# The order of TensorE's work in the slots of a quantised attention, and the engine that takes its results

**Trace summary.** One profiled execution on the slowest core, in us unless ns is written; L12 is line 12 of the kernel. 1 busy time (PEld: TensorE's weight loads), 2 busy tenths in 40 slices (PEclk: granted clock), 3 DMA queues, 4 the chain that ended last, 5 costly groups with the idle time before them and its releaser, 6 DMA issues. The chain is left out here.

```text
span 1103.4 us, 26282 instructions; the slowest of 8 cores (1097.5 to 1103.4 us)
## 1 busy us (share of the span) xinstructions
PE 934.0 (85%) x10617; PEld 501.9 (45%) x10618; DVE 879.1 (80%) x1173; ACT 746.6 (68%) x1284; POOL 629.1 (57%) x771
## 2 busy tenths in 40 slices
PE   5599999975559999999999999999998576499954
PEld 2479999963213333343333343333333244155522
DVE  2579999979898999999999999999973444388745
ACT  3258888876217888888888888888888321076943
POOL 3366666640117888888888888888889820011100
PEclk9789999986659999999999999999999768599975
DMA  7436767539800333312333213333000593500000
GB/s 206 117 77 132 160 145 149 131 94 133 109 18 2 47 46 47 43 21 31 47 46 47 31 17 46 47 47 46 2 2 2 127 134 84 133 1 2 1 1 10
DMA packets 48734, 71.26 MB, mean 65 GB/s; under 512 B 7740, under 2 KB 43146, under 8 KB 47058
## 3 DMA queue, kind: packets, MB, share of 16 engines
q1 hardware_dynamic: 48614, 69.59, 34.3%
HBM read 52.21 MB, written 17.36 MB: 63 GB/s over the span
## 5 line engine op out<-in xcount | busy, mean ns | idle before, releaser
L1154 ACT ACTIVATE v_raw<-PS 126x512 f32<-126x512 f32 (+1 forms) x832 | 444.9, 587 | 130.0 <-PE PS L1094 92.8
L1185 DVE TENSOR_REDUCE mx_a<-PS 128x1 f32<-128x992 f32 x416 | 482.0, 1188 | 29.5 <-PE PS L1065 24.8
L1046 POOL TENSOR_SCALAR v_raw<-v_raw 126x1024 f16<-126x1024 f32 (+1 forms) x416 | 429.6, 1033 | 90.6 <-ACT v_raw L1154 75.2
L1113 PE MATMUL PS<-v_raw,ones_a 126*32 126x256 f32 x3264 | 263.7, 392 | 1.4 <-POOL v_raw L1046 0.4
L573 PE MATMUL PS<-wkv_parts,ctx_parts 128*128 128x256 f16 (+1 forms) x1224 | 162.2, 275 | 13.6 <-DVEq L633 13.6
L573 PEld LDWEIGHTS PS<-wkv_parts,ctx_parts 128*128 128x128 f16 (+1 forms) x1224 | 118.5, 99 | 29.3 <-issue 14.1
L1116 PE MATMUL PS<-v_raw,v 128*16 128x256 f16 x1632 | 122.4, 275 | 0.0
L1113 PEld LDWEIGHTS PS<-v_raw,ones_a 126*32 126x32 f32 x3264 | 68.4, 108 | 118.2 <-POOL v_raw L1046 82.6
L1094 PE MATMUL PS<-v_raw 51*128 51x256 f16 x1020 | 100.7, 274 | 12.4 <-ACT v_raw L1154 11.9
L1065 PE MATMUL PS<-v_raw 51*128 51x496 f16 x520 | 100.3, 383 | 4.0 <-DVE mx_a L1185 3.9
L619 POOL TENSOR_TENSOR v<-v 126x512 f16<-126x512 f32 x51 | 59.1, 1159 | 71.6 <-ACT v L713 71.6
(11 more groups left out here) (330 smaller groups left out, 1171.1 us busy)
## 6 DMA issues: line engine op xcount, KB each, us to landing
v<-in_ctxT_dram SPq DMA_DIRECT2D x50, 252.0 KB, 3.6
d_k<-v SPq DMA_DIRECT2D x32, 378.0 KB, 6.4
v_raw<-d_k SPq DMA_DIRECT2D x30, 200.8 KB
v_raw<-d_k SPq DMA_DIRECT2D x30, 199.4 KB
K_a<-d_k SPq DMA_DIRECT2D x18, 200.8 KB
K_a<-d_k SPq DMA_DIRECT2D x18, 199.4 KB
K_a<-d_k SPq DMA_DIRECT2D x3, 800.5 KB
d_k<-k1p SPq DMA_DIRECT2D x2, 800.5 KB
```

The lines of the kernel that those rows point to most:

```text
L1046: g.tensor_scalar(p[0:KT, k % RE, xs, :], e[0:KT, k % RE, xs, :], 1.0, SHIFT, ALU.mult, ALU.add).then_inc(rounded, 1)
L1113: pe.matmul(out(x, 2 * HD), ones[0:r, :], e[0:r, k % RE, x, :], start=(g == 0), stop=False, **where(x))
L1154: a.activation(e[0:KT, k % RE, 2 * h:2 * h + js, :].rearrange("p x t -> p (x t)"), self.PS[0:KT, (2 * k + h) % E_BANKS, 0:js * T], ACT.Exp ...
L1185: v.tensor_reduce(mx[:, n % 2, t, c:c + 1], banks[:, :, 0:CW], AX.XY, ALU.max).then_inc(ring_taken, 1)
```

**Timings so far.**

| | before |
|---|---|
| median of 3 runs | 1107.61 us (1105.79 to 1111.74) |
| the profiled execution, its own time | 1105.52 us |
| its span, slowest core | 1103.4 us |
| PE busy over the span | 934.0 us (85%) |
| DVE busy | 879.1 us (80%) |
| ACT busy | 746.6 us (68%) |
| POOL busy | 629.1 us (57%) |
| in the stretch 500 to 600 us: PE, DVE, ACT, POOL busy | 96.81, 92.82, 83.29, 83.37 us |
| granted TensorE clock in that stretch | 1.00 |
| the 16 gathers (ACT, L1145), first and last start | 365.9 us and 864.3 us, 0.390 us each |
| the 16 fold copies (DVE, L1180) | 0.225 us each, and 19.0 us of idle time of DVE before them, waiting for the fold products |

**Task.**

```python
def _fq_unsigned(x, axis):
    s = jnp.maximum(jnp.max(x, axis=axis, keepdims=True) / 255.0, 1e-08)
    q = jnp.clip(jnp.round(x / s), 0.0, 255.0) * s
    return x + jax.lax.stop_gradient(q - x)

# first attention: 16 heads of 16, 256 queries, 1601 keys and values per core's batch element
q = _fq_sym(jnp.transpose(q * scale, (0, 2, 1, 3)), axis=-1)
k = _fq_sym(jnp.transpose(k, (0, 2, 1, 3)), axis=-1)
v = _fq_sym(jnp.transpose(v, (0, 2, 1, 3)), axis=2)
attn = jnp.einsum('bhqd,bhkd->bhqk', q, k)
attn = jax.nn.softmax(attn.astype(jnp.float32), axis=-1)
attn = _fq_unsigned(attn, axis=-1)
out = jnp.einsum('bhqk,bhkd->bhqd', attn, v)

# the whole
x = x + jnp.tanh(g_xattn[0]) * first_attention(_layernorm(x), ctx)
x = x + jnp.tanh(g_ffn[0]) * first_ffn(_layernorm(x))
x = x + jnp.tanh(g_xattn[1]) * second_attention(_layernorm(x), ctx)
x = x + jnp.tanh(g_ffn[1]) * second_ffn(_layernorm(x))
```

**Patch.** Inside a slot TensorE's order becomes scores, sums, first ring place, value products, other ring places; it was scores, first ring place, sums, value products, other places. The sums wait for the exponents, the value products for the rounding. The products of each slot are made three slots later without exception, those of slots 0 to 3 too. The gather of the head before moves in ScalarE's program from behind slot 3 to between the two exponents of slot 2. The fold moves from slot 5 to slot 8, and ScalarE copies its result where VectorE did, with a semaphore of its own. In a slot with a turn two ring places stand between sums and values.

```diff
--- before.py
+++ after.py
@@ -920,7 +920,7 @@
         CW = -(-max(sh.HKEYS) // (CHUNKS * 16)) * 16
         NM = NT * CHUNKS
         SLOTS, RE = 2, self.RE
-        SPLIT_AT, FIRST_PLACES, FOLD_AT = 20, 1, 5
+        SPLIT_AT, FOLD_AT = 20, 8
         LAG, TURN, AHEAD = 3, NSL - 3, 8
         assert CW <= BANK and NM == NSL
         SHIFTED = math.log(255.0)
@@ -940,7 +940,7 @@
 
         def av_slot(g):
 
-            return max(g + LAG, LAG + 2 + g // 2)
+            return g + LAG
         assert max(av_slot(g) for g in range(NSL)) == NSL + LAG - 1
 
         pieces = [("piece", n, j) for n in range(HEADS) for j in range(NM)]
@@ -961,6 +961,8 @@
         maxima_turned = [ring.index(("turn", n, 0)) + 1 for n in range(HEADS)]
         folded = [ring.index(("fold", n, 0)) + 1 for n in range(HEADS)]
 
+        taken_to = [sum(kind != "fold" for kind, _, _ in ring[:i + 1]) for i in range(len(ring))]
+
         with ExitStack() as ctx:
             Qm, Qe, e, p = self.Qm0, self.Qe0, self.e0, self.p0
             ones = self.sb(ctx, "ones" + tag, [P, 2 * HD])
@@ -972,7 +974,7 @@
             ld_q = self.q0_loaded
             qe_loaded, init, m_found = self.qe0_loaded, S("init"), S("m_found")
             m_zeroed = S("m_zeroed")
-            ring_full, ring_taken, m_split = (S(n) for n in ("ring_full", "ring_taken", "m_split"))
+            ring_full, ring_taken, fold_taken, m_split = (S(n) for n in ("ring_full", "ring_taken", "fold_taken", "m_split"))
             scores_e, exp_done, rounded, av_done = (S(n) for n in ("scores_e", "exp_done", "rounded", "av_done"))
             gathered = S("gathered")
             block = ctx.enter_context(nc.Block())
@@ -1050,8 +1052,10 @@
             def _(pe):
                 def ring_place(i):
                     kind, n, j = ring[i]
-                    if i >= SLOTS:
-                        pe.wait_ge(ring_taken, i + 1 - SLOTS)
+                    if i >= SLOTS and ring[i - SLOTS][0] == "fold":
+                        pe.wait_ge(fold_taken, ring[i - SLOTS][1] + 1)
+                    elif i >= SLOTS:
+                        pe.wait_ge(ring_taken, taken_to[i - SLOTS])
                     banks = pair(i)
                     if kind == "piece":
 
@@ -1086,7 +1090,7 @@
 
                     k = n * NSL + g
                     if g == 0:
-                        pe.wait_ge(ring_taken, maxima_turned[n])
+                        pe.wait_ge(ring_taken, taken_to[maxima_turned[n] - 1])
                     if k >= 1:
                         pe.wait_ge(exp_done, 2 * k - 1)
                     tiles = tiles_of(g)
@@ -1097,24 +1101,32 @@
                         if lt == tiles[-1][2]:
                             ins.then_inc(scores_e, 1)
 
-                def av(n, g):
+                def av_out(x, rows):
+                    return O[32 * x:32 * x + rows, :]
+
+                def av_at(x):
+                    return dict(tile_position=(0, 32 * x), skip_group_check=True)
+
+                def av_sums(n, g):
 
                     k = n * NSL + g
-                    pe.wait_ge(rounded, k + 1)
+                    pe.wait_ge(exp_done, 2 * k + 2)
                     if k == 0:
                         pe.wait_ge(init, INITS)
                         pe.wait_ge(self.v_sums_loaded, 16)
                     if g == 0 and n >= 1:
                         pe.wait_ge(gathered, n)
-                    out = lambda x, rows: O[32 * x:32 * x + rows, :]
-                    where = lambda x: dict(tile_position=(0, 32 * x), skip_group_check=True)
                     for h, j, lt in tiles_of(g):
                         x, r = HALVES * h + j, tile_rows(h, lt)
-                        pe.matmul(out(x, 2 * HD), ones[0:r, :], e[0:r, k % RE, x, :], start=(g == 0), stop=False, **where(x))
+                        pe.matmul(av_out(x, 2 * HD), ones[0:r, :], e[0:r, k % RE, x, :], start=(g == 0), stop=False, **av_at(x))
+
+                def av_values(n, g):
+                    k = n * NSL + g
+                    pe.wait_ge(rounded, k + 1)
                     for h, j, lt in tiles_of(g):
                         x = HALVES * h + j
-                        last = pe.matmul(out(x, HD), self.v0[:, h * HT + lt, n * HD:(n + 1) * HD], p[:, k % RE, x, :],
-                                         start=False, stop=(lt == last_of(j)), **where(x))
+                        last = pe.matmul(av_out(x, HD), self.v0[:, h * HT + lt, n * HD:(n + 1) * HD], p[:, k % RE, x, :],
+                                         start=False, stop=(lt == last_of(j)), **av_at(x))
                     last.then_inc(av_done, 1)
 
                 for i in range(BEFORE):
@@ -1125,14 +1137,15 @@
                         e_group(n, g)
                     elif g == 0:
                         self.turn_weights(pe, M_BANK)
-                    for i in places[:FIRST_PLACES]:
+                    due = [(m, x) for m in (n, n - 1) if 0 <= m < HEADS for x in range(NSL) if av_slot(x) == g + (n - m) * NSL]
+                    for m, x in due:
+                        av_sums(m, x)
+                    first = 2 if any(ring[i][0] == "turn" for i in places) else 1
+                    for i in places[:first]:
                         ring_place(i)
-                    for x in range(NSL):
-                        if n < HEADS and av_slot(x) == g:
-                            av(n, x)
-                        if 1 <= n <= HEADS and av_slot(x) == g + NSL:
-                            av(n - 1, x)
-                    for i in places[FIRST_PLACES:]:
+                    for m, x in due:
+                        av_values(m, x)
+                    for i in places[first:]:
                         ring_place(i)
 
             @block.scalar
@@ -1143,6 +1156,11 @@
                     if n >= 2:
                         a.wait_ge(ring_full, folded[n - 2])
                     a.activation(og[:, n % 2, :], O, ACT.Copy).then_inc(gathered, 1)
+
+                def take_fold(n):
+                    a.wait_ge(ring_full, folded[n])
+                    a.activation(self.otok[:, :, n, :], pair(folded[n] - 1)[:, 0, 0:NT * 2 * HD].rearrange("p (t d) -> p t d", t=NT),
+                                 ACT.Copy).then_inc(fold_taken, 1)
 
                 for k in range(HEADS * NSL):
                     n, g = divmod(k, NSL)
@@ -1153,9 +1171,12 @@
                         a.wait_ge(scores_e, 2 * k + h + 1)
                         a.activation(e[0:KT, k % RE, 2 * h:2 * h + js, :].rearrange("p x t -> p (x t)"),
                                      self.PS[0:KT, (2 * k + h) % E_BANKS, 0:js * T], ACT.Exp).then_inc(exp_done, 1)
-                    if g == LAG and n >= 1:
-                        gather(n - 1)
+                        if g == LAG - 1 and n >= 1 and h == 0:
+                            gather(n - 1)
+                    if g == FOLD_AT and n >= 1:
+                        take_fold(n - 1)
                 gather(HEADS - 1)
+                take_fold(HEADS - 1)
 
             @block.vector
             def _(v):
@@ -1168,6 +1189,8 @@
                         self.quantise_weights(v)
                         self.take_weights(v, M_BANK)
                         v.sem_inc(self.w_taken, 1)
+                    if kind == "fold":
+                        continue
                     v.wait_ge(ring_full, i + 1)
                     if kind == "turn":
                         if n == 0:
@@ -1176,19 +1199,16 @@
                         v.tensor_copy(Qe[maxima_rows(0), n, :], turned[maxima_rows(0), :])
                         v.tensor_copy(Qe[maxima_rows(1), n, :], turned[maxima_rows(1), :]).then_inc(ring_taken, 1)
                         continue
-                    if kind == "fold":
-                        v.tensor_copy(self.otok[:, :, n, :], banks[:, 0, 0:NT * 2 * HD].rearrange("p (t d) -> p t d", t=NT)).then_inc(ring_taken, 1)
-                        continue
                     t, c = divmod(j, CHUNKS)
                     if j == 0 and n >= 2:
                         v.wait_ge(m_found, n - 1)
                     v.tensor_reduce(mx[:, n % 2, t, c:c + 1], banks[:, :, 0:CW], AX.XY, ALU.max).then_inc(ring_taken, 1)
                     if j == NM - 1:
-                        v.wait_ge(ring_taken, i + 1)
+                        v.wait_ge(ring_taken, taken_to[i])
                         if n >= 2:
                             v.wait_ge(m_split, n - 1)
                         v.tensor_reduce(ms[:, n % 2, 0, :], mx[:, n % 2, :, :], AX.X, ALU.max).then_inc(m_found, 1)
-                v.wait_ge(ring_taken, len(ring))
+                v.wait_ge(ring_taken, taken_to[-1])
 
     def second_attention(self):
```

**Effect.** The edit cost 5.8% of the run time.

| | before | changed |
|---|---|---|
| median time | 1107.03 us | 1172.16 us |
| ratio, 95% interval | | 1.0583 (1.0555 to 1.0611) |
| profiled execution, its own time | 1105.52 us | 1172.35 us |
| its span, slowest core | 1103.4 us | 1170.3 us |
| PE busy over the span | 934.0 us | 1018.7 us |

What follows compares the result with a forecast made beforehand. TensorE's order of work was taken to bound the first attention: 26 slots of 1.41 us (36.7) plus about 0.8 make a head 37.5, 4.3 more, some 60 to 68 us over sixteen heads; 1168 us expected, within 1098 to 1185.

Steps and rivals of the forecast that it cites:

- TensorE sets the pace: In the first attention TensorE's own order of work sets the pace, one slot taking 1.22 us; VectorE could go faster.
- A passage costs about 0.1 us: Inside a slot, passing between key products and column-group products costs about 0.1 us; four instead of two make about 1.41.
- A head takes 33.2 us before: First attention, kernel before: 26 slots of 1.21 us are 31.5, plus 1.7 for fold, turn and waits.
- The time of a head beside its slots: Per head, 1.7 us for fold, turn and waits falls to about 0.8 as VectorE's fold wait and doubled value slots go.
- VectorE's wait of 1.2 us for each fold: At each fold VectorE waits 1.2 us; this wait was to go, helping leave about 0.8 us beside the slots.
- The moved gather costs only ScalarE's idle time: Moved gather and fold cost ScalarE under 1 us a head, which its idle time holds.
- 4.3 us a head and 60 to 68 us in all: First attention: a head goes from 33.2 to 37.5 us, 4.3 more, some 60 to 68 us over sixteen heads.
- The rival: Passages hidden, slot stays 1.21 us; a smoother head start returns about 1 us of each 33.2, near 1090 us; faster 0.2.

**Why the prediction was right, and what in it was off.**

The main cause is TensorE's order inside a slot. TensorE works through its program in order and was the engine that set the pace, and the change made it alternate between two kinds of products four times a slot where it had alternated twice: key products (scores and maxima pieces, weights of 51 rows by 128 columns, two halves of the rows at once) and column-group products (sums and value products, weights of 126 or 128 rows by 32 or 16 columns, four groups at once). Each passage from one kind to the other costs about 0.10 to 0.11 us. A slot went from 1.21 to 1.42 us and a full head of 26 slots from 33.54 to 38.05 us; the kernel went from 1107.03 to 1172.16 us, by a factor of 1.0583 (1.0555 to 1.0611).

That the order is the cause, and not the rest of the change, is shown from both sides:

| full head, us (kernel, us) | gather, fold and value slots as before | as changed |
|---|---|---|
| scores, piece, sums, values | 33.54 (1109.12) | 32.67 (1094.55) |
| scores, sums, piece, values | 38.36 (1181.1) | 38.05 (1172.16) |

The lower right time was not taken beside the other three; the kernel before took 1107.03 us beside it. Down a column the order adds 4.82 and 5.38 us a head. The second is close to 26 slots of two more passages, 26 x 0.21 = 5.5. In the left column slots 3 and 4 hold no sums and value products and so no passages, and 24 x 0.21 = 5.0. That the number of passages counts, and not where the sums stand, is shown by the order scores, sums, value products, piece: sums right behind the scores, the piece latest of all, yet two passages, a slot of 1.21 us, a head of 32.80 us and 1097.39 us in all. Nor is a change of data type what costs: float32 sums behind float16 value products start 0.11 us after them, while float16 value products behind a float16 piece start 0.31 us after it, against 0.22 us for scores behind a piece. Nor is it the wait for a semaphore in front of each group of products: with only the order put back every group has the same waits as in the changed kernel, and the slot is 1.21 us.

Point by point, what had been forecast and what came. At the start of a head, beside its slots, come the gather (ScalarE copies the finished head's sums and value products out of their bank), the fold (TensorE adds up their four column groups) and the turn (TensorE turns the next head's maxima).

- TensorE sets the pace. Right: with 0.2 us more in its slot, every other engine's busy share fell (VectorE 92.82 to 84.16 us in 100, ScalarE 83.29 to 74.05), and ScalarE's and VectorE's idle time now ends with TensorE's products.
- A passage costs about 0.1 us, two more a slot make it 1.41. Right, measured 1.42: scores 0.32 for the forecast 0.33, sums 0.57 for 0.55, piece 0.32 for 0.30, value products 0.21 for 0.23.
- A head takes 33.2 us before. Off: that was a mean over all heads, with the last two, which are shorter (32.84 and 29.16 us between the last three gathers). A full head took 33.54 us.
- The time of a head beside its slots, for fold, turn and the waits at its start, shrinks from 1.7 to 0.8 us. With the old order the rest of the change gave 0.87 us a head back (33.54 to 32.67), about the 0.9 forecast. With the new order it gave only 0.31 (38.36 to 38.05), for making the value slots even fills slots 3 and 4 too, and each pays its two more passages: 2 x 0.21 = 0.4 us of the 0.56 that are missing. One reason given for the shrinking was wrong in size: VectorE's wait of 1.2 us for each fold was a mean, 19.0 us over 16 folds. Fourteen of them waited 0.59 us and the last two 9.46 and 1.31. Nor did this wait go: in the changed kernel VectorE idles 0.80 us behind a fold and 0.23 us elsewhere.
- The moved gather costs only ScalarE's idle time. This step missed. In the changed kernel the gather waits 0.43 us for the value products, takes 0.38 us, and the next head's first sums wait for it, TensorE idle for 0.25 us; the scores stand 1.74 us apart there (599.08 and 600.82) instead of 1.42. With the old order and the same gather they stand 1.52 us apart instead of 1.21. So this slot costs a head 0.3 us in either order. The fold adds 0.56 us and the turn 0.25, and the short last slot of a head takes 0.11 off: 1.02 us beside the 26 slots, where 0.8 was forecast.
- 4.3 us a head and 60 to 68 us in all. Measured 4.51 us for a full head and 66.9 us between the spans. Sixteen times 4.51 would be 72; the last two heads lose less, 2.08 and 0.76 us. In the last head no piece parts the sums from the value products, so that a slot has two passages in either kernel. The size of a head's loss was put a little low and the number of full heads too high, and the two errors cancelled in part.

The rival, that the passages stay hidden and the smoother start of a head leads to about 1090 us, fell with the 1.42 us slot. But its second half is real: with only the order put back the kernel took 1094.55 us, 0.9853 of the kernel before (0.9828 to 0.9879). Which of the moved gather, the fold in slot 8 on ScalarE and the even value slots brings it was not tried one by one. VectorE still waits 0.58 us after each fold there: TensorE spends 0.56 us on the fold products, and the pieces on both sides of it start 1.78 us apart (531.55 and 533.33) instead of 1.21.

What makes a passage cost is seen in the weight loads as far as the trace goes. Between products of one kind the next weights are loaded under the running products, 0.09 to 0.21 us ahead; at a passage the load begins only with its own first product, 0.00 to 0.01 us ahead of it. The Trainium skill, "TensorEngine Tiling (Array Packing)", Key Properties, says that changing the tiling mode, as against the tile, drains TensorE. The trace agrees as to where the time goes: it is lost at the passages between row halves and column groups and not between sums and value products, with 0.10 to 0.11 us each time; it does not show the drain itself. That it is the mode, and not the shape of the weights in another sense, was not tried by itself.

**What to carry to other kernels.**

Where one engine works in order and its products are of two shapes of weights, count how often a repeated slot passes from one shape to the other and keep products of one shape side by side; 0.1 us a passage is 8% of a slot of 1.2 us. Price it before the change by comparing, in the timeline, the distance from start to start of equal products with a like and with an unlike follower. And do not take freedom from a wait as a gain before the trace shows that the wait is ever open: sums and value products, three slots behind the exponents, were not held up by the rounding, so freeing the sums from it bought nothing in the slot, which is 1.21 us with and without that wait.

**What the runs showed of the hardware.**

- The profile counts the cost of a passage as busy time of TensorE. With the order alone changed TensorE was busy 97.21 us in 100 and made 1216 product instructions, where it had been busy 96.81 us and made 1398. With the whole change it was busy 99.26 us and made 1230, and with the order put back 99.35 us and 1424. So the rise from 97 to 99 us comes from the rest of the change, and the passages take an eighth of the products with hardly a trace in the busy share. They show only as idle time of the weight loads, put down to "issue" or to the last semaphore.
- The idle time named after an engine misleads here. Before, the sums' weight load is listed as waiting 0.31 us for GpSimd; with the order put back and the sums freed from the rounding it is the same 0.31 us, now put down to ScalarE. Likewise it is listed as waiting 0.21 us for ScalarE in the changed kernel, and with the order scores, sums, value products, piece the same 0.21 us, at the same place behind the scores, is listed as "issue".
